# Axial attention over a 128x128 map: V formed from stationary weights, biases added straight into the large q and k array, probabilities transposed two pairs at a time

**Profile.** One profiled execution on the slowest core, in us unless ns is written; L12 is line 12 of the kernel. 1 busy time (PEld: TensorE's weight loads), 2 busy tenths in 40 slices (PEclk: granted clock), 3 DMA queues, 4 the chain that ended last, 5 costly groups with the idle time before them and its releaser, 6 DMA issues.

```text
span 3004.9 us, 64111 instructions
## 1 busy us (share of the span) xinstructions
PE 2741.8 (91%) x22016; PEld 2455.5 (82%) x22016; DVE 1453.8 (48%) x2436; ACT 801.7 (27%) x1793; POOL 605.6 (20%) x737
## 2 busy tenths in 40 slices
PE   8998999999999999999999989999899989989863
PEld 8997888878888788888888878887888879889642
DVE  2226434564446543465444744448344474445763
ACT  1214212342223321233222422225222242223410
POOL 0001211221222211121221211112121222221331
PEclk9999999999999999999999999999999999999986
DMA  5540888868888688887888868887698878887899
GB/s 185 160 154 16 291 298 279 284 222 287 298 303 275 229 296 277 298 278 231 299 294 293 279 217 292 309 297 258 235 301 305 305 238 280 290 286 248 292 394 390
DMA packets 284107, 808.87 MB, mean 269 GB/s; under 512 B 20992, under 2 KB 21632, under 8 KB 283904
## 3 DMA queue, kind: packets, MB, share of 16 engines
q1 hardware_dynamic: 148736, 537.66, 49.2%
q10 hardware_dynamic: 135168, 268.45, 29.5%
HBM read 537.59 MB, written 268.44 MB: 268 GB/s over the span
## 4 chain that ended last, share of the span: by engine, by line
PE 41%; DMA 34%; issue 13%; DVE 5%; POOL 2%; SPq 1%; ACT 1%; POOLq 0%; DVEq 0%; ACTq 0%
PE psum L396 26%; DMA out<-x 18%; DMA x<-x 14%; PE psum L381 7%; DVE x L713 3%; PE psum L417 2%; PE psum L509 2%; DMA out<-QK 2%; POOL pr L324 1%; PE psum L407 1%; PE psum L447 1%; PE psum L453 1%; PE psum L487 1%; POOL s_hl L300 1%; SPq L212 1%
## 5 line engine op out<-in xcount | busy, mean ns | idle before, releaser
L396 PE MATMUL psum<-wqkv,x 128*128 128x192 f32 x8192 | 1453.8, 333 | 99.6 <-DMA x<-x 69.8
L396 PEld LDWEIGHTS psum<-wqkv,x 128*128 128x128 f32 x8192 | 1379.9, 195 | 138.8 <-issue 115.6
L713 DVE SCALAR_TENSOR_TENSOR x<-psum,bias_o,x 128x1024 f32<-128x1024 f32 x472 | 605.5, 1284 | 320.3 <-DMA x<-x 190.2
L746 DVE TENSOR_TENSOR qk_t<-psum,bias_qkv 128x256 f32<-128x256 f32 x512 | 217.1, 424 | 922.4 <-PE psum L396 922.4
L381 PE MATMUL psum<-s_hl,wo_hi 128*128 (+1 forms) x1024 | 471.8, 461 | 95.6 <-DVE x L713 57.1
L601 ACT ACTIVATE v_t<-psum 128x128 f32<-128x128 f32 x512 | 142.0, 277 | 1478.2 <-DVE qk_t L746 1478.1
L381 PE MATMUL psum<-s_hl,wo_lo 128*128 (+1 forms) x1024 | 414.8, 405 | 0.0
L300 POOL TENSOR_TENSOR s_hl<-S_late,s_hl (+1 forms) x182 | 232.4, 1277 | 725.1 <-ACT s_hl L581 681.2
L279 POOL COPY QK<-qk_t 128x512 f32 (+1 forms) x256 | 149.7, 615 | 914.0 <-DVE qk_t L746 914.0
L381 PEld LDWEIGHTS psum<-s_hl,wo_hi 128*128 128x128 f32 x1024 | 200.6, 196 | 160.5 <-DVE x L713 77.0
L381 PEld LDWEIGHTS psum<-s_hl,wo_lo 128*128 128x128 f32 x1024 | 201.7, 197 | 24.1
(11 more groups left out here) (39 smaller groups left out, 1882.9 us busy)
## 6 DMA issues: line engine op xcount, KB each, us to landing
x<-x ACTq DMA_DIRECT2D x256, 1024.0 KB, 7.3
x<-x SPq DMA_DIRECT2D x472, 512.0 KB, 6.3
out<-x SPq DMA_DIRECT2D x472, 512.0 KB, 7.2
QK<-x SPq DMA_DIRECT2D x40, 512.0 KB, 5.7
out<-QK SPq DMA_DIRECT2D x40, 512.0 KB, 8.1
wqkv<-wqkv_t SPq DMA_DIRECT2D x1, 384.0 KB, 7.1
qk_t<-wo_t SPq DMA_DIRECT2D x2, 128.0 KB, 8.0
bias_qkv<-qkv_b SPq DMA_DIRECT2D x1, 64.0 KB, 7.3
```

What stands on the lines that cost most here:

```text
L396: last = nc.tensor.matmul(bank[p % 2][:, r * 3 * D:(r + 1) * 3 * D], x1[slot][:, k, at:at + W], wqkv[:, k, :], start=(k == 0), stop=(k == ...
L713: nc.vector.scalar_tensor_tensor(out=x_in, in0=ps.rearrange("p a n -> p (a n)"), scalar=bias_o[:, o:o + 1], in1=x_in, op0=ALU.add, op1=ALU ...
L746: nc.vector.tensor_tensor(qk_t[:, :, j:j + 2, 2 * p // PAIRS, :], bank[p % 2][:, 0:6 * D].rearrange("p (r q d) -> p q r d", r=2, q=3)[:, 0:2],
```

**Starting point.**

| | before |
|---|---|
| device time, median of 3 runs | 3004.48 us (2992.23 to 3007.21) |
| the profiled execution | 3006.85 us, span 3004.9 us |
| TensorE matmul, weight load | 2741.8 us (91%), 2455.5 us (82%) |
| VectorE, ScalarE, GpSimd | 1453.8 us (48%), 801.7 us (27%), 605.6 us (20%) |
| DMA | 808.87 MB, mean 269 GB/s; 394 and 390 GB/s in the last two fortieths |
| mean granted clock | 0.966 of full speed |
| L396 matmuls of q, k and v | 1453.8 us in 8192 records; idle ahead of them 99.6 us, of it 69.8 for DMA of x, 27.9 on issue |
| DMA of x1 (1024 KB), x2 (512 KB), store (512 KB) | median 7.3, 6.3, 7.2 us from issue to landing |

**Computes.**

```python
qkv = jnp.einsum('bchw,oc->bohw', x, qkv_w) + qkv_b[None, :, None, None]
q, k, v = jnp.split(qkv, 3, axis=1)
energy_h = jnp.einsum('bqhw,bkhw->bwqk', q, k)      # one 64x64 matrix a column
out_h = jnp.einsum('bwqk,bkhw->bqhw', softmax(energy_h, axis=-1), v)
energy_v = jnp.einsum('bqhw,bkhw->bhqk', q, k)      # one 64x64 matrix a row
out_v = jnp.einsum('bhqk,bkhw->bqhw', softmax(energy_v, axis=-1), v)
out = gamma * (out_h + out_v)
out = jnp.einsum('bchw,oc->bohw', out, out_w) + out_b[None, :, None, None] + x
```

**Change tried.** V of four rows is now formed with its 64 columns of weights stationary and 256 columns of `x` streamed, in two column tiles of 64 (`v_rows`), straight into the bank that the V transposes wrote; `v_t` and those transposes are gone. q and k alone are formed with `x` stationary (`qk_rows`, 128 columns streamed, one bank for four rows). VectorE adds their bias straight into `QK`; `qk_t` and the GpSimd copy are gone. GpSimd normalizes the row probabilities ahead of their transpose (`norm_rows`), where VectorE did it while it wrote S. The probabilities are transposed in twos (128x128, half as many), `es` is gone, and the loop over steps is unrolled on TensorE. ScalarE issues the loads of `x1` behind the V matmuls of that slot. The diff, cut to its core:

```diff
-            def copy_qk(b, s):
-                pool.wait_ge(qk_kept, qk_due)
-                pool.reg_add(qk_due, qk_due, PAIRS)
-                for q in range(2):
-                    nc.gpsimd.tensor_copy(QK[:, q, bass.ds(s * ROWS, ROWS), :],
-                                          qk_t[:, q].rearrange("p j a d -> p (j a) d")).then_inc(qk_stored, 1)
+            def norm_rows(b, s):
+                pool.wait_ge(v_rs, b * STEPS + s + 2)
+                nc.gpsimd.tensor_tensor(pr[0][:], pr[0][:], rs[0][:].unsqueeze(2).broadcast_to([P, GPAIRS, D]),
+                                        ALU.mult).then_inc(v_norm, 1)
...
-            def qkv(b, s, p):
-                t = b * STEPS + s
-                slot = 2 * p // CHUNK
-                if 2 * p % CHUNK == 0:
+            def qk_rows(b, s, p):
+                t = b * STEPS + s
+                slot = p // 2
+                if p % 2 == 0:
                     pe.wait_ge(x1_loaded[slot], (t + 1) * 16)
-                pe.wait_ge(v_kept, t * PAIRS + max(p - 1, 0) + 1)
-                for r in range(2):
-                    at = (2 * p % CHUNK + r) * W
+                    pe.wait_ge(qk_kept, t * SLOTS + slot + (0 if slot else 1))
+                for r in range(2 * p % CHUNK, 2 * p % CHUNK + 2):
                     for k in range(KT):
-                        last = nc.tensor.matmul(bank[p % 2][:, r * 3 * D:(r + 1) * 3 * D],
-                                                x1[slot][:, k, at:at + W], wqkv[:, k, :],
+                        last = nc.tensor.matmul(bank[slot][:, r * 2 * D:(r + 1) * 2 * D],
+                                                x1[slot][:, k, r * W:(r + 1) * W], wqkv[:, k, 0:2 * D],
                                                 start=(k == 0), stop=(k == KT - 1))
-                last.then_inc(qkv_done, 1)
+                if p % 2 == 1:
+                    last.then_inc(qkv_done, 1)
+            def v_rows(b, s, slot):
+                t = b * STEPS + s
+                if slot == 0:
+                    pe.wait_ge(v_stored, t + 1)
+                half = CHUNK // 2 * W
+                for k in range(KT):
+                    for a in range(2):
+                        last = nc.tensor.matmul(vt_ps[a * D:(a + 1) * D, slot * half:(slot + 1) * half],
+                                                wqkv[:, k, 2 * D:3 * D], x1[slot][:, k, a * half:(a + 1) * half],
+                                                start=(k == 0), stop=(k == KT - 1))
+                last.then_inc(vt_done, 1)
             def exps_t(b, s):
                 t = b * STEPS + s
-                pe.wait_ge(v_exp, t + 2)
+                pe.wait_ge(v_norm, t + 2)
                 pe.reg_add(bd_due, bd_due, 2)
-                for j in range(PAIRS):
-                    last = nc.tensor.transpose(pt_ps[0:D, j * P:(j + 1) * P], pr[0][:, j, :], ident[:])
+                for m in range(PAIRS // 2):
+                    last = nc.tensor.transpose(pt_ps[:, m * P:(m + 1) * P], pr[0][:, 2 * m:2 * m + 2, :], ident[:])
                 last.then_inc(pv_done, 1)
             def apply_rows(b, s):
...
                 t = b * STEPS + s
                 for p in range(PAIRS):
-                    if later(b) and not lag and p == 1:
+                    if later(b) and not lag and p == 2:
                         for k in range(2):
                             pe.wait_ge(s_added[k], s_due[k])
-                    qkv(b, s, p)
-                    if lag and p == 0:
+                    qk_rows(b, s, p)
+                    if p == 1:
+                        v_rows(b, s, 0)
+                    if lag and p == 2:
                         exps_t(b, s - 1)
-                    if lag and p == 1:
+                    if lag and p == 3:
                         apply_rows(b, s - 1)
                     if beside is not None:
                         project(b - 1, beside, p)
...
                 if not later(b) and not lag:
                     pe.wait_ge(ident_ready, 1)
+                v_rows(b, s, 1)
                 pe.wait_ge(v_sub, t + 1)
-                pe.wait_ge(v_stored, t + 1)
-                for n in range(2):
-                    pe.wait_ge(qk_kept, t * PAIRS + PAIRS // 2 + n + 2)
-                    for j in range(2 * n, 2 * n + 2):
-                        for a in range(2):
-                            last = nc.tensor.matmul(e_ps[a * D:(a + 1) * D, j * D:(j + 1) * D], qk_t[:, 0, j, a, :],
-                                                    qk_t[:, 1, j, a, :], start=True, stop=True)
-                    if n == 1:
-                        last.then_inc(ev_done, 1)
-                    pe.wait_ge(v_kept, t * PAIRS + PAIRS // 2 + n + 2)
-                    for j in range(2 * n, 2 * n + 2):
-                        last = nc.tensor.transpose(vt_ps[:, j * P:(j + 1) * P], v_t[:, j, :, :], ident[:])
-                last.then_inc(vt_done, 1)
+                pe.wait_ge(qk_kept, (t + 1) * SLOTS + 1)
+                for y in range(PAIRS):
+                    for x in range(2):
+                        row = s * ROWS + CHUNK * x + 2 * (y % 2) + y // 2
+                        last = nc.tensor.matmul(e_ps[x * D:(x + 1) * D, y * D:(y + 1) * D], QK[:, 0, row, :],
+                                                QK[:, 1, row, :], start=True, stop=True)
+                last.then_inc(ev_done, 1)
             def round_of_steps(b, r):
                 for u in range(ROUND):
...
-                    if i == 0:
+                    if i == 1:
                         exps_t(b, STEPS - 1)
-                    if i == 1:
+                    if i == 2:
...
             def image(b, second):
                 if second:
-                    round_of_steps(b, 0)
-                    with pe.Fori(1, STEPS // ROUND) as r:
+                    for r in range(STEPS // ROUND):
                         round_of_steps(b, r)
                 else:
-                    step(b, 0, False, None)
-                    with pe.Fori(1, STEPS) as s:
-                        step(b, s, True, None)
+                    for s in range(STEPS):
+                        step(b, s, s > 0, None)
                 middle(b, second)
             opened(pe, qkv_done, vt_done, ev_done, pv_done, ov_done, ch_done, eh_done, ph_done, *oh_done)
...
             def step(b, s, lag, split, following):
                 t = b * STEPS + s
-                act.wait_ge(vt_done, t + 1)
-                for p in range(PAIRS):
-                    act.wait_ge(qk_kept, t * PAIRS + p + 2)
-                    nc.scalar.activation(v_t[:, 2 * p % PAIRS:2 * p % PAIRS + 2, 2 * p // PAIRS, :],
-                                         bank[p % 2][:, 0:6 * D].rearrange("p (r d) -> p r d", r=2)[:, :, 2 * D:],
-                                         ACT.Copy).then_inc(v_kept, 1)
-                    if lag and p == 0:
-                        diagonal(b, s - 1)
-                    if following and 2 * (p + 1) % CHUNK == 0:
-                        load_x1(*following, 2 * p // CHUNK)
-                    if split is not None and p == 1:
-                        high_parts(b - 1, split, *source(split))
-                act.wait_ge(vt_done, t + 2)
+                act.wait_ge(vt_done, t * SLOTS + 2)
+                if following:
+                    load_x1(*following, 0)
+                if split is not None:
+                    high_parts(b - 1, split, *source(split))
+                if lag:
+                    diagonal(b, s - 1)
+                act.wait_ge(vt_done, t * SLOTS + 3)
+                if following:
+                    load_x1(*following, 1)
                 nc.scalar.activation(V[:, bass.ds(s, 1), :, :, :].rearrange("p o w j c -> p j (o w) c"),
                                      vt_ps[:].rearrange("p (j w c) -> p j w c", j=PAIRS, c=2),
                                      ACT.Identity, bias=bias_v[:]).then_inc(v_stored, 1)
                 act.wait_ge(v_sub, t + 2)
-                act.wait_ge(pv_done, t + 1)
-                nc.scalar.activation(pr[0][:], es[0][:], ACT.Exp).then_inc(v_exp, 1)
+                nc.scalar.activation(pr[0][:], pr[0][:], ACT.Exp).then_inc(v_exp, 1)
...
                 dve.wait_ge(ov_done, t + 2)
-                nc.vector.tensor_tensor(S[:, bass.ds(s * PAIRS, PAIRS), :],
-                                        ov_ps[:].rearrange("p (j w) -> p j w", j=PAIRS),
-                                        over(rs[0], W), ALU.mult).then_inc(s_set, 1)
+                nc.vector.tensor_copy(S[:, bass.ds(s * PAIRS, PAIRS), :],
+                                      ov_ps[:].rearrange("p (j w) -> p j w", j=PAIRS)).then_inc(s_set, 1)
             def step(b, s, lag, beside, kept=None):
                 t = b * STEPS + s
-                dve.wait_ge(ev_done, t + 1)
-                dve.wait_ge(qk_stored, 2 * t + 1)
-                for p in range(PAIRS):
-                    dve.wait_ge(qkv_done, t * PAIRS + p + 2)
-                    j = 2 * p % PAIRS
```

(112 more changed lines are left out.)

**Effect.** Slower: a run takes 2.9% more time than it did.

The changed kernel took 3090.81 us (median of 4 runs, 3064.76 to 3106.0) against 3000.61 us for the kernel before (4 runs): a ratio of 1.029, with a 95% interval of 1.021 to 1.037. It is slower. The profiled execution took 3064.76 us, the fastest of the four, with a span of 3062.6 us and a mean granted clock of 0.953, so the trace shows 58 of the 90 us between the medians.

What follows compares the result with a forecast made beforehand. Bound: TensorE in projecting row steps, the ring of x2 stores in steps after them. 50 to 100 us over 128 steps, about half hidden in seven images, plus 25 and 10 to 20: 60 us off, 2945 us, range 2860 to 3040.

Steps and rivals of the forecast that it cites:

- about 8 us left: Second x1 load, now starting only behind the last V matmul: about 8 us left, against a median landing of 7.3.
- the ring of stores: Row stage: x2 stores and adds, some 20 us, hold steps after projecting ones, hiding about half the gain in seven images.
- The overlap of the column tiles: V matmuls: 32 added records of 256 columns take 3.5 us a step if tiles overlap, 6.9 us one by one.
- The rival of the prediction: V matmuls: column tiles don't overlap, a step gets 3 us longer, time about 3250 us; slower overall was given 0.22.
- The TensorE sum: Row stage step on TensorE: 3.0 + 0.9 - 3.5, 0.4 us gained, perhaps 0.8 with q and k at full pace.
- The unrolled loop: Loop over steps on TensorE: unrolling gives back perhaps 25 us of the 27.9 us idle on issue.
- The column stage: Column stage: halved transposes of the probabilities give back 10 to 20 us.

**Why the prediction was wrong.**

The forecast was a gain of 60 us, to 2945 us; measured was a loss of about 3%, 3090.81 us. The main cause is the time at which the second `x1` load is issued. In the changed kernel V of a step's second four rows is formed last, behind the row attention and the last projection, and the buffer stays held until then; the next load starts late, and TensorE's wait on these loads rose from 69.8 to 200.8 us. With these V matmuls alone moved up, behind q and k of the same rows, the change took 2965.43 us, 0.9% less than the kernel before; with that load alone issued later, the kernel before took 3080.64 us, 3.2% more.

- **The step that failed.** The prediction saw that the second load now starts behind the last V matmul, set "about 8 us left" until it is needed against a median landing of 7.3 us, and charged nothing. The 8 us are right for a step with projections (8.2 us in the trace), but in one without them, the first in every four, only 6.1 us of other work stand between that V matmul and the first use. The 7.3 us is the median of all loads of the old program; in the row stage of the changed kernel loads on the chain mostly took 9 to 10 us (8.8 to 12.2 in the first image with projections). Both margins are negative, by some 1 to 2 and some 4 us. So 21 steps without projections went from 284.5 to 384.6 us, more than the whole loss, while the 84 projecting steps went from 1578.4 to 1550.2.
- **A ring, and not only a margin.** Hold, issue and load follow each other through one buffer. Before, a projecting step held it for some 6.7 us (two groups of q, k and v at 2.60, a projection of 0.92, 0.6 until the issue), which with 9 to 10 us of load is 16 to 17 us, at or just under the step of 16.94 us. After, the hold was 8.8 to 10.2 us, the ring 18 to 19 us, and the step 16.6 us of TensorE work. In projecting steps this cost nothing in sum, since there it took the place of the ring of stores that had held them before: their wait for VectorE's adds went from 38.6 us to none.
- **What it did not name: the clock.** A wait of 2.07 us left the granted clock at 0.50, and the group behind it took 3.51 us in place of 1.78. That lengthens the hold, and so the ring, further. In the changed kernel its share was not isolated. In the kernel before with the load alone issued later, where the matmuls and their order are the old ones, TensorE was busy 13.9 us longer in a span 70.3 us longer; the rest was idle time, a part of which slower groups may have caused.
- **The overlap of the column tiles was right.** Sixteen V records of 256 columns take 1.88 to 1.90 us, 118 ns each; at the pace of the old matmuls (0.85 ns a column) one by one they would take 217. In the trace the two records of a pair start 7 to 8 ns apart and the next pair some 208 ns behind. The rival of the prediction, tiles that don't overlap and 3250 us, did not occur: the loss has another cause than the one that was feared. The Trainium skill ("TensorE: Matmul & The Clock Gate", Part 3) says that matmuls in different column tiles of the array run at the same time; the trace agrees, with 118 ns.
- **The TensorE sum was right in size.** A gain of 0.4 us a step, perhaps 0.8, was forecast. A projecting step went from 16.94 to 16.6 us where nothing was waited for, and fifteen steps of the first image from 202.5 to 193.8 us, 0.6 each. q and k ran at 1.78 us for sixteen records, 111 ns each, a little faster than the 115 ns assumed.
- **The unrolled loop gave little.** Some 25 us of the 27.9 us of idle time on issue were to come back; 23.2 us stayed, in six waits as before. The term was put down to the wrong loop: in both kernels all six stand at the start of an image (one of 4.32 us ahead of the first q and k), where the loop over images remains.
- **The column stage gave less than the 10 to 20 us set for it.** Its transposes of probabilities were busy 24.8 us less (79.6 to 54.8), but the seven stretches of a middle and the first step behind it took 662.3 us, after 668.2.
- **The ring of stores did hide part of the gain**, but only once the new ring was gone. With V moved up, stores of `x2` were again 17% of the chain and the projections waited 86.9 us for VectorE's adds. With constant weights in those matmuls, so that the load hangs on q and k alone, the kernel took 2935.17 us, 1.9% less than before. That is near the 60 us forecast, though the loop and the column stage gave less than their terms, so the closeness is in part luck.

**What to carry to other kernels.**

When a second consumer of a loaded buffer is put in, write down the ring of that buffer: from landing to its last reader, plus issue, plus the landing time on the busy stretch of the chain (not the program's median), and compare it with the step, with the shortest kind of step first; here the steps with the least work lost the most. Put all readers of a buffer next to each other, and let work that doesn't need the buffer come behind the one that frees it; here moving sixteen records by two pieces of the step was worth 125 us. A faster engine makes such a ring tighter, since the step it has to fit in gets shorter.

**What the runs showed of the hardware.**

- Two column tiles of 128x64 overlap almost fully on float32: 118 ns a record of 256 columns, where one by one would be 217 at the pace of the old matmuls, with weight loads of 64 columns in between and no idle time of the matmuls in front of the group (0.0 us over 4096 records). The two tiles' records start 7 to 8 ns apart.
- The median landing of the same 1 MB loads moved with the time of their issue alone: 7.3 us in the kernel before, 9.0 us with the second one issued some 2 us later, with the same bytes. The loads and stores of `x2` landed sooner there, in 5.2 and 5.5 us by the median instead of 6.3 and 7.2. In the first image, without traffic of `x2`, the 1 MB loads of the changed kernel landed in 5.3 us.
- After only 2.07 us of wait, with TensorE busy without a break from 1509.5 us up to it, the granted clock was at 0.50; after a wait of 0.98 us it was at 1.00.
- The order of groups has a price on TensorE: the same eight records of the row attention took 0.93 us behind q and k and 1.12 us behind V in column tiles; the sixteen of the energies took 0.47 us behind V and 0.62 us behind a projection.
